# A fused DLRM tower on one core: another order of the matmuls around the first and the last batch tile

### Which function is being tuned?

```python
# 512 samples, 26 tables of 128-wide rows, 27 features a sample
e = stack([tbl_f[ids[:, f]] for f in range(26)], axis=1)
combined = concatenate([dense[:, None, :], e], axis=1)            # 512 x 27 x 128
inter = einsum('bfd,bgd->bfg', combined, combined)                # Gram matrix of each sample
z = concatenate([dense, inter[:, iu0, iu1]], axis=1)              # 351 pairs above the diagonal
h = concatenate([z, dense], axis=1)                               # 607
h = maximum(h @ W1 + b1, 0)      # 512
h = maximum(h @ W2 + b2, 0)      # 256
y = h @ W3                       # 1
```

### What was edited?

The first row group that fills VectorE's packing of tile 0 goes between the two Gram blocks of tile 0, with the dense part of the first layer for two banks behind it. For the last tile, all layers of tile 2 come ahead of the Gram products; the dense parts of the first layer of tile 3 stand between the Gram blocks; 12 transposes whose results nobody reads stand where VectorE packs; the pair parts of the first layer run by pair tile over four banks (two of them in the rows' PSUM buffer); and the last second layer runs by input block. The packing has a semaphore for each of its two copies, and in the last tile ScalarE makes the second copy. Ahead of the one-hot products stand 24 transposes of the identity that nobody reads. The fourth one-hot table has one block fewer on ScalarE and one more on VectorE.

```diff
-ACT_CHUNKS = [1, 1, 2, 2, 2, 2, 2, 2, 2, 2, 2]
+ACT_CHUNKS = [1, 1, 2, 1, 2, 2, 2, 2, 2, 2, 2]
-FILL = [([(1, 3), (2, 0)], []), ([(2, 1), (2, 2)], [(2, 3)]), ([(3, 0), (3, 1)], [(3, 2), (3, 3)]), ([], [])]
+MID_FILL = [(1, 3)]
+FILL = [([(2, 0)], []), ([(2, 1), (2, 2)], [(2, 3)]), ([(3, 0)], [(3, 1)]), ([(3, 2)], [(3, 3)])]
+WARM_UP, WARM_ROWS, WARM_PACK = 24, 0, 12
...
+        def h1_out(t, m):
+            return rows_ps[:, m % 2, 0, :] if t == TILES - 1 and m >= 2 else h1_ps[m]
...
             def turn_pairs(t):
-                pe.wait_ge(packed, t + 1)
...
+                    if n <= 1:
+                        pe.wait_ge(packed_second if n else packed_first, t + 1)
...
+                order = [(m, k) for m in range(H2C) for k in range(H1C)]
+                if t == TILES - 1:
+                    order.sort(key=lambda mk: mk[1])
...
+            def warm_up():
+                pe.wait_ge(ident_ready, 1)
+                for n in range(WARM_UP):
+                    nc.tensor.transpose(out_ps[:, n % 4, :], ident[:, :], ident[:, :])
+            def keep_warm(count):
+                pe.wait_ge(pairs_ready, TILES - 1)
+                for n in range(count):
+                    nc.tensor.transpose(turn_ps[:, n % 3, :], ident[:, :], ident[:, :])
+            warm_up()
...
-            for first, end in GRAM_BLOCKS:
-                gram_products(0, first, end)
+            gram_products(0, *GRAM_BLOCKS[0])
+            turn_rows(MID_FILL)
+            layer1_dense(0, 0)
+            layer1_dense(0, 1)
+            gram_products(0, *GRAM_BLOCKS[1])
             turn_rows(FILL[0][0])
             turn_pairs(0)
             turn_rows(FILL[0][1])
-            for t in range(1, TILES):
-                layer1(t - 1, 0)
-                layer1(t - 1, 1)
+            for t in range(1, TILES - 1):
+                layer1(t - 1, 0, with_dense=t > 1)
+                layer1(t - 1, 1, with_dense=t > 1)
...
             t = TILES - 1
             for m in range(H1C):
-                layer1(t, m)
+                layer1(t - 1, m)
+            turn_rows(FILL[t][0])
+            layer2(t - 1)
+            layer3(t - 1)
+            keep_warm(WARM_ROWS)
+            turn_rows(FILL[t][1])
+            gram_products(t, *GRAM_BLOCKS[0])
+            layer1_dense(t, 0)
+            layer1_dense(t, 1)
+            layer1_dense(t, 2)
+            layer1_dense(t, 3)
+            gram_products(t, *GRAM_BLOCKS[1])
+            keep_warm(WARM_PACK)
+            turn_pairs(t)
+            for n in range(PAIR_TILES):
+                for m in range(H1C):
+                    layer1_pairs(t, m, n)
             layer2(t)
             layer3(t)
...
+            act.wait_ge(gram_ready, t + 1)
+            act.wait_ge(pairs_turned, PAIR_TILES * t)
+            take_rect(nc.scalar.copy, 1).then_inc(packed_second, 1)
...
+            relu1_odd(t - 1)
+            relu2_odd(t - 1)
+            pack(t)
+            keep_pairs(t)
```

More of the change, by code:

```diff
@@ L140, in dlrm_tower_kernel @@
         gram_done, half_ready, gram_ready = sem("gram_done"), sem("half_ready"), sem("gram_ready")
-        packed = sem("packed")
+        packed_first, packed_second = sem("packed_first"), sem("packed_second")
         pairs_turned, pairs_ready = sem("pairs_turned"), sem("pairs_ready")
@@ L177, in load_hot_ids, with take_rect @@
                             ).then_inc(hot_ids_in[n], 16)
+        def take_rect(copy, n):
+            first, step, cols = RECTS[n]
+            at = sum(HALF * c for _, _, c in RECTS[:n])
+            g = gram[:, :, :]
+            src = bass.AP(g.tensor, g.offset + first, [list(g.ap[0]), [step, HALF], [1, cols]])
+            return copy(pairs[:, at:at + HALF * cols].rearrange("p (r k) -> p r k", r=HALF), src)
         @block.sync
@@ L289, in turn_pairs, with layer1_dense @@
                 for n in range(PAIR_TILES):
[L290 to L294, removed]
+                    if n <= 1:
+                        pe.wait_ge(packed_second if n else packed_first, t + 1)
+                    nc.tensor.transpose(turn_ps[0:PAIR_ROWS, n, :], pairs[:, n * PAIR_ROWS:(n + 1) * PAIR_ROWS],
+                                        ident[:, :]).then_inc(pairs_turned, 1)
+            def layer1_dense(t, m):
                 if t == 0 and m == 0:
@@ L302, in layer1, with layer1_pairs @@
                     pe.wait_ge(h1_odd, 2 * t)
-                if m >= 2:
+                if m >= 2 and t < TILES - 1:
                     pe.wait_ge(h1_odd if m % 2 else h1_even, 2 * t + 1)
-                nc.tensor.matmul(h1_ps[m], w1x[:, m * P:(m + 1) * P], dense_t[:, t * P:(t + 1) * P],
+                nc.tensor.matmul(h1_out(t, m), w1x[:, m * P:(m + 1) * P], dense_t[:, t * P:(t + 1) * P],
                                  start=True, stop=False)
-                if m == 0:
+            def layer1_pairs(t, m, n):
+                if m == 0 and n == 0:
                     pe.wait_ge(pairs_ready, t + 1)
+                done = nc.tensor.matmul(h1_out(t, m), w1p[:, n, m * P:(m + 1) * P], pairs_t[:, n, :],
+                                        start=False, stop=n == PAIR_TILES - 1)
+                if n == PAIR_TILES - 1:
+                    done.then_inc(h1_done, 1)
+            def layer1(t, m, with_dense=True):
+                if with_dense:
+                    layer1_dense(t, m)
                 for n in range(PAIR_TILES):
-                    last = nc.tensor.matmul(h1_ps[m], w1p[:, n, m * P:(m + 1) * P], pairs_t[:, n, :],
-                                            start=False, stop=n == PAIR_TILES - 1)
-                last.then_inc(h1_done, 1)
+                    layer1_pairs(t, m, n)
             def layer2(t):
@@ L318, in layer2 @@
                     pe.wait_ge(y_ready, t)
[L319 to L325, removed]
+                order = [(m, k) for m in range(H2C) for k in range(H1C)]
+                if t == TILES - 1:
+                    order.sort(key=lambda mk: mk[1])
+                for m, k in order:
+                    if m == 0:
+                        pe.wait_ge(h1_odd if k % 2 else h1_even, 2 * t + k // 2 + 1)
+                    done = nc.tensor.matmul(h2_ps[m], w2_sb[:, k, m * P:(m + 1) * P], h1[:, k, :],
+                                            start=k == 0, stop=k == H1C - 1)
+                    if k == H1C - 1:
+                        done.then_inc(h2_done, 1)
             def layer3(t):
@@ L416, in relu1_even @@
                     act.wait_ge(h1_done, H1C * t + m + 1)
-                    nc.scalar.activation(h1[:, m, :], h1_ps[m], ACT.Relu, bias=b1_sb[:, m:m + 1]).then_inc(h1_even, 1)
+                    nc.scalar.activation(h1[:, m, :], h1_out(t, m), ACT.Relu, bias=b1_sb[:, m:m + 1]).then_inc(h1_even, 1)
             def relu2_even(t):
@@ L443, in _ @@
                 keep_rows(FIRST_FILL[q])
+            keep_rows(MID_FILL)
             keep_rows(FILL[0][0])
             keep_rows(FILL[0][1])
-            for t in range(1, TILES):
+            for t in range(1, TILES - 1):
                 relu1_even(t - 1)
@@ L452, in _ @@
             t = TILES - 1
+            relu1_even(t - 1)
+            keep_rows(FILL[t][0])
+            relu2_even(t - 1)
+            keep_y(t - 1)
+            keep_rows(FILL[t][1])
+            act.wait_ge(gram_ready, t + 1)
+            act.wait_ge(pairs_turned, PAIR_TILES * t)
+            take_rect(nc.scalar.copy, 1).then_inc(packed_second, 1)
             relu1_even(t)
@@ L488, in pack @@
                 if t >= 1:
[L489 to L497, removed]
+                    dve.wait_ge(pairs_turned, PAIR_TILES * t)
+                if t < TILES - 1:
+                    take_rect(nc.vector.tensor_copy, 0).then_inc(packed_first, 1)
+                    take_rect(nc.vector.tensor_copy, 1).then_inc(packed_second, 1)
+                else:
+                    take_rect(nc.vector.tensor_copy, 0).then_inc(packed_first, 1)
             def keep_pairs(t):
-                dve.wait_ge(pairs_turned, t + 1)
+                dve.wait_ge(pairs_turned, PAIR_TILES * (t + 1))
                 nc.vector.tensor_copy(pairs_t[:, :, :], turn_ps[0:PAIR_ROWS, 0:PAIR_TILES, :]).then_inc(pairs_ready, 1)
@@ L505, in relu1_odd @@
                     dve.wait_ge(h1_done, H1C * t + m + 1)
-                    nc.vector.tensor_scalar(h1[:, m, :], h1_ps[m], b1_sb[:, m:m + 1], 0.0, ALU.add, ALU.max
+                    nc.vector.tensor_scalar(h1[:, m, :], h1_out(t, m), b1_sb[:, m:m + 1], 0.0, ALU.add, ALU.max
                                             ).then_inc(h1_odd, 1)
```

### What does the profiler show before the change?

The page is one execution under the profiler, slowest core; times in us unless marked ns, Lnnn a source line. Parts: engine busy times, 40 slices in busy tenths (PEclk is TensorE's granted clock), DMA queues, the critical chain, the costliest instruction groups (busy, mean ns, idle before and its releaser), DMA issues.

```text
span 113.1 us, 3535 instructions
## 1 busy us (share of the span) xinstructions
PE 98.6 (87%) x1508; PEld 81.8 (72%) x1508; DVE 64.7 (57%) x170; ACT 62.2 (55%) x93; POOL 68.0 (60%) x67
## 2 busy tenths in 40 slices
PE   0059999969999999999997955999999999999992
PEld 0047888846867688888885743988988898988990
DVE  4194999949979999999980016011711171118211
ACT  4084979999999999999975002101260127111220
POOL 2777787877887788877787776777677100000000
PEclk9999999999999999999999997699999999999999
DMA  1799997863738199951111212122112100000000
GB/s 38 227 331 374 392 391 271 268 193 134 213 111 271 44 297 330 243 167 29 52 46 46 68 54 52 46 72 54 48 52 68 30 6 0 6 0 9 6 0 1
DMA packets 6366, 14.25 MB, mean 126 GB/s; under 512 B 1838, under 2 KB 2990, under 8 KB 6350
## 3 DMA queue, kind: packets, MB, share of 16 engines
q1 hardware_dynamic: 4430, 10.09, 27.0%
q0 software_dynamic: 1920, 3.94, 11.6%
HBM read 14.01 MB, written 0.00 MB: 124 GB/s over the span
## 4 chain that ended last, share of the span: by engine, by line
PE 80%; ACT 5%; DVE 4%; issue 4%; DMA 3%; SPq 0%; DVEq 0%
PE work_ps L252 20%; PE work_ps L253 18%; PE gram_ps L279 11%; PE work_ps L310 10%; PE work_ps L323 7%; PE rows_ps L265 5%; PE work_ps L305 4%; DMA hot_ids_sb<-hot_ids 3%; PE work_ps L290 2%; PE work_ps L330 2%; DVE hot L474 2%; ACT distance L381 1%; DVE gram L484 1%; ACT feat L394 1%; ACT table_hi L370 1%
## 5 line engine op out<-in xcount | busy, mean ns | idle before, releaser
L224 POOL DMA_INDIRECT rows<-tbl,ids_sb x60 | 67.2, 1120 | 19.3 <-issue 18.0
L252 PE MATMUL work_ps<-hot,table_hi 128*128 128x512 f32 x80 | 33.8, 422 | 8.0 <-DVE table_lo L464 7.0
L474 DVE TENSOR_SCALAR hot<-hot_ids_sb,row_no 128x512 fp32r<-128x512 int16 x80 | 35.2, 481 | 2.7 <-DMA hot_ids_sb<-hot_ids 2.7
L253 PE MATMUL work_ps<-hot,table_lo 128*128 128x512 f32 x80 | 32.5, 406 | 0.0
L252 PEld LDWEIGHTS work_ps<-hot,table_hi 128*128 128x128 f32 x80 | 15.8, 198 | 14.0 <-DVE table_lo L464 7.0
L464 DVE TENSOR_TENSOR table_lo<-table,table_hi 128x256 fp32r<-128x256 f32 x50 | 20.4, 417 | 4.0 <-ACT table_hi L370 3.9
L253 PEld LDWEIGHTS work_ps<-hot,table_lo 128*128 128x128 f32 x80 | 15.8, 197 | 2.9
L370 ACT CAST table_hi<-table 128x1280 fp32r<-128x1280 f32 (+2 forms) x12 | 12.9, 1079 | 6.3 <-DMA table<-tbl 6.3
L279 PE MATMUL gram_ps<-feat 128*32 128x26 f32 x1024 | 13.1, 194 | 3.1 <-issue 2.4
L506 DVE TENSOR_SCALAR h<-work_ps,b_sb 128x128 f32<-128x128 f32 x8 | 2.8, 350 | 20.9 <-PE work_ps L310 20.9
L279 PEld LDWEIGHTS gram_ps<-feat 128*32 128x32 f32 x1024 | 10.9, 109 | 5.3 <-issue 4.3
(11 more groups left out here) (33 smaller groups left out, 66.5 us busy)
## 6 DMA issues: line engine op xcount, KB each, us to landing
table<-tbl SPq DMA_DIRECT2D x6, 640.0 KB, 4.2
table<-tbl SPq DMA_DIRECT2D x4, 512.0 KB, 9.0
rows<-tbl,ids_sb POOLq DMA_INDIRECT x60, 3.2
hot_ids_sb<-hot_ids SPq DMA_DIRECT2D x1, 896.0 KB, 10.5
w1p<-w_pairs SPq DMA_DIRECT2D x1, 702.0 KB
table<-tbl SPq DMA_DIRECT2D x2, 256.0 KB, 4.3
w1d<-w_dense SPq DMA_DIRECT2D x1, 512.0 KB
w_sb<-w SPq DMA_DIRECT2D x1, 512.0 KB
```

The costliest lines, as they stand in the source:

```text
L224: nc.gpsimd.indirect_dma_start(rows[:, t, c - GATHER0, :], None, tables[f - 1], bass.IndirectOffsetOnAxis(ap=ids_sb[:, t, f - 1:f], axis=0 ...
L252: nc.tensor.matmul(hot_ps[:, q % 4, :], table_hi[:, q % HI_RING, k, :], moving, start=k == 0, stop=False)
L253: nc.tensor.matmul(hot_ps[:, q % 4, :], table_lo[:, q % LO_RING, k, :], moving, start=False, stop=k == chunks(q) - 1).then_inc(hot_used, 1)
L474: nc.vector.tensor_scalar(hot[:, n % HOT_RING, :], hot_ids_sb[:, q, :], row_no[:, counts.index(chunks(q)), k:k + 1], None, ALU.is_equal).t ...
```

### What were the times without the change?

| what | before |
|---|---|
| time, median of 3 runs | 116.78 us (113.8, 116.78, 116.85) |
| time of the profiled execution | 114.95 us |
| its span | 113.1 us |
| TensorE matmul busy | 98.6 us (87%) |
| VectorE busy | 64.7 us (57%) |
| ScalarE busy | 62.2 us (55%) |
| GpSimd busy | 68.0 us (60%) |
| mean granted TensorE clock | 0.985 |

### Faster or slower?

New time over old: 1.032, so slower.

| what | before | after |
|---|---|---|
| time, median | 115.95 us (4 runs, 113.8 to 116.85) | 118.04 us (4 runs, 117.49 to 118.99) |
| span of the profiled execution | 113.1 us | 116.3 us |
| ratio, after to before | | 1.032, interval 1.017 to 1.047 |
| mean granted TensorE clock | 0.985 | 0.971 |
| TensorE matmul busy | 98.6 us | 104.7 us |

The change made the kernel slower: by 2.1 us in the medians, by 3.2 us in the two traces.

A forecast was written before the change was run, and what follows sets the result against it. The prediction took TensorE to bound the kernel from about 75 us to the end. It summed tail 2.5, start -0.3 and middle -0.7 to +1.5 us and forecast 118.0 us, between 114.9 and 120.0 us.

The forecast's parts named there:

- Tail: +2.5 us: Last tile, about 75 us to the end: moving tile 2's layers ahead of the Gram products bares hidden work, +2.5 us.
- the packing: Last tile: VectorE's packing of tile 3 loses its cover, about 1.9 us less 0.29 us for ScalarE's copy, +1.6 us.
- the turned pairs' copy: Last tile: the 0.56 us copy of the turned pairs loses its cover, +0.5 us.
- the last row group's copy: Last tile: this copy ahead of the Gram products costs an estimated +0.4 us.
- The new bank order gives nothing back: Last tile: the new bank order gains nothing, since one copy still waits for all three pair tiles.
- The earlier products end in the same wait: Start: VectorE waited for the ids' DMA and ScalarE, not TensorE, so warm-up and moved block give only -0.3 us.
- The middle: -0.7 us: Middle: the filled Gram gap may shorten slow matmuls after the packing wait, which stays with less to fill it; -0.7 us.

### Why was the prediction right and where it was wrong?

The prediction forecast 118.0 us, slower than the 116.78 us then known, between 114.9 and 120.0 us; 118.04 us was measured, beside 115.95 us of before over all runs. The direction and the range held. The sum behind them did not: it was +1.5 us, and the traces show +3.2 us, made up of -1.3 us at the start, +0.4 us in the middle and +4.1 us in the tail.

**The main cause of the outcome is the new order of the last tile.** With the old order put back alone, the kernel had a span of 112.3 us and took 114.17 us beside 115.27 us of before; with the new order alone the span was 117.5 us against 113.1 us. From tile 1's second layer on TensorE bounds the kernel, and before the change its work waited for only 0.60 us on the path to the end. In the new order it waited for 4.69 us, in six places (in one of them transposes whose results nobody reads ran meanwhile), and the stretch to the end grew from 20.99 to 25.12 us.

**"Tail: +2.5 us" was mis-sized: +4.1 us.** The step summed three covers that fall away, and all three came true a little above their size: the packing 1.81 us (forecast 1.6), the turned pairs' copy 0.64 us (0.5), the last row group's copy 0.56 us (0.4, an estimate for which no row was named). It missed two. One could have been read from the diff: with tile 2's third layer right behind its second, TensorE waits for the second ReLU, 0.43 us. The other is a stall that no engine releases: before, tile 2's first layer stood between the two Gram blocks, and issue cost 0.17 us; with only eight short dense matmuls between them it cost 0.81 us. By the traces TensorE waited there for its next instructions, as the last section shows.

**What the runs showed of the tail's parts.** The covers do not add up one by one. Starting from a last tile with the new bank order and with tile 2's layers interleaved, putting the second and third layer ahead of the second Gram block cost 0.90 us, not 2.2, mostly because a stall of 1.00 us in the other order became one of 0.26 us. From there, moving the dense parts off the pairs' copy cost 0.74 us, turning the last row groups late 0.38 us, and putting both Gram blocks together 2.35 us. So the largest single step was the one that the prediction did not price: Gram products without other work between them. These steps were measured, in one trace each, from a neighbouring kernel, not from the changed one, where eight dense matmuls stay between the blocks; their sum is not the change's loss.

**"The new bank order gives nothing back" held.** With the bank order new and the rest of the last tile nearly as before the kernel took 114.81 us, with the whole last tile put back 114.17 us (in another set of runs): no gain to be seen.

**"The earlier products end in the same wait", -0.3 us at the start, was wrong: -1.34 us.** The last row group of the one-hot stage was turned at 60.53 us before and at 59.19 us after. The wait in question was VectorE's for ScalarE's copy of the fifth table's high part, 1.68 us before; it was 0.21 us after. The prediction named ScalarE as a releaser, but gave the warm-up and the moved block only 0.3 us together, though the diff takes a block of one-hot work (0.72 + 0.63 us on ScalarE) away from exactly there. This is read from the traces; no run separated the block from the warm-up. The warm-up did speed the first products: the first one-hot matmuls started every 0.23 us and not every 0.43 us, but the gain met a wait of 0.84 us for VectorE at 11 us, and the turning of the dense rows began only 0.36 us earlier.

**"The middle: -0.7 us" did not come: +0.4 us.** From the start of tile 0's Gram products to that of tile 1's second layer 28.63 us passed before and 29.00 us after. In all nine traces with the new first tile it was 27.4 to 29.7 us, in the two with the old one 27.3 and 28.6 us: no gain to be seen. The moved work did not do away with the stall in these Gram products: one of 1.17 us stood there still, after 1.25 us before, and in the nine traces it was between 0.21 and 1.17 us with the same code. And with less left to fill the packing wait (1.44 us against 1.24 us), the clock went to half again: the first 12 pair matmuls took 2.93 us, all at half. By the Trainium skill, "TensorE: Matmul & The Clock Gate", section "What's actually happening", the gate is either at a half or fully open, and recent activity opens it; the trace agrees, with granted clocks of 0.50 and 1.00 in the stretches that hold only one of them, and the half one behind the wait.

**The unread transposes were no cost in the changed kernel.** The prediction took them as filler and left them out of the sum. Without them the kernel took 120.07 us, 2 us more: TensorE was then busy for only 0.94 of 4 us, and the pair parts ran at granted clocks of 0.55 to 0.59. They can cost: with the new last tile alone a stall of 1.90 us fell among them, and the turning of the pairs began 1.7 us after these were packed.

**That the median landed at 118.0 us is partly luck.** By the traces the sum was 1.7 us too small, by the medians (+2.1 us) 0.6 us, and the base it was added to, 116.78 us, stood 0.8 us above the median of the larger set. Base and sum make 118.3 us; the forecast of 118.0 us gives no reason for the difference. And inside the sum the start and the tail were both taken too small, in opposite directions.

### What carries over to other kernels?

Where TensorE bounds the end of a kernel, work of the tile before is the cover for the other engines' steps; moving it ahead to make the last chain shorter bares every one of them, and each wait has to be priced, the small ones between layers too. A run of very short matmuls also uses up instructions faster than they came here: 256 of them, which 128 Gram products use in 1.22 us, took at least 3.05 us wherever TensorE stood for the next ones, so longer matmuls among the short ones are worth their place. If a wait of TensorE can't be avoided, unread transposes that keep the clock up can be worth more than they cost, as long as they end before the wait does.

### What did the runs show of the hardware that was not expected?

TensorE's stalls by "issue" inside the last tile's Gram products, with no engine to wait for and almost no DMA traffic, were 0.17 us (a first layer between the blocks), up to 0.26 us (more layers between), 0.81, 0.89 and 1.23 us (eight dense matmuls between) and 1.92 and 2.35 us (nothing between). They do not simply vanish where work stands between the blocks: with the last tile put back, one of 1.55 us stood inside tile 2's second layer, between two of its matmuls.

The traces show what these stalls have in common. Count the records of TensorE (matmuls, weight loads and its semaphore instructions) from the first one on. From 60 us on, the eleven traces have 28 stalls of over 0.1 us inside a run of work and without a releaser. Each of them stands behind 961 records or a whole multiple of 256 more, whatever instruction comes there: a Gram product, a matmul of the second layer or an unread transpose. And each ends 1.24 to 1.53 us after a transfer of 16 KB on the queue that carries instructions has landed. Where TensorE reached such a place later than that, it did not stand, and it never went on sooner. So these are waits for the next 256 instructions; that is read from the traces, and no run varied it alone. In the kernel with the blocks together, the transfer began between 100.2 and 100.45 us and filled this share of what 16 DMA engines have in these 0.25 us:

```profile
q8 instruction: 1, 0.02, 27.4%
```

That is 0.274 x 16 x 0.25 = 1.10 us; it began at 100.29 us and landed at 101.39 us, and the stall ran from 100.75 to 102.68 us. The count also tells why the last tile put back had a stall that the kernel before did not have: the 24 unread transposes at the start are 48 more records, and with them the place behind 3009 records moves from tile 3's first layer into tile 2's second.

By the Trainium skill, "Runtime: NRT & Kernel Launch", section "Instruction fetch mechanics", each engine's instructions are refilled in blocks of 16 KiB while it executes, and crossing a block's end is mostly hidden. The traces agree with the blocks; hidden the crossing was at most of them, but at these 28 it cost from 0.11 to 2.35 us.
